# Gathered expert tokens: transposes by TensorE replaced by DMA transposes from the sync engine

**Trace summary.** One profiled execution on the slowest core, in us unless ns is written; L12 is line 12 of the kernel. 1 busy time (PEld: TensorE's weight loads), 2 busy tenths in 40 slices (PEclk: granted clock), 3 DMA queues, 4 the chain that ended last, 5 costly groups with the idle time before them and its releaser, 6 DMA issues.

```text
span 1602.0 us, 35146 instructions
## 1 busy us (share of the span) xinstructions
PE 1156.6 (72%) x9470; PEld 999.8 (62%) x9471; DVE 1070.4 (67%) x1914; ACT 544.4 (34%) x1169; POOL 807.0 (50%) x716
## 2 busy tenths in 40 slices
PE   6588846277999993455576775347999999999900
PEld 6466635235888883444465565324888888888800
DVE  5868779985777773444478879985555555555567
ACT  3367855301222221222366666510222222222200
POOL 1243327605666645777554400223777777777500
PEclk8599965557999996555599995555999999999955
DMA  9011003203555564333211103401232222222289
GB/s 261 17 40 26 26 27 132 92 1 102 167 159 169 162 153 145 105 104 98 66 52 39 40 13 119 144 27 41 85 92 92 89 92 92 92 92 91 76 281 361
DMA packets 133229, 162.62 MB, mean 102 GB/s; under 512 B 36664, under 2 KB 112960, under 8 KB 132928
## 3 DMA queue, kind: packets, MB, share of 16 engines
q1 hardware_dynamic: 106304, 88.67, 17.4%
q0 software_dynamic: 26880, 73.44, 16.6%
HBM read 99.14 MB, written 62.91 MB: 101 GB/s over the span
## 4 chain that ended last, share of the span: by engine, by line
PE 51%; DVE 17%; issue 13%; POOL 8%; DMA 3%; ACT 3%; DVEq 2%; SPq 2%; ACTq 1%; POOLq 0%
PE bank L755 18%; PE bank L769 18%; POOL arena L532 8%; PE bank L729 4%; PE bank L741 4%; DMA arena<-expert_outputs 2%; DVE arena L1135 2%; PE bank L664 2%; DVE X L1042 1%; DVE stats L1047 1%; DVE arena L1143 1%; PE bank L618 1%; DVE arena L1018 1%; PE bank L589 1%; PE bank L653 1%
## 5 line engine op out<-in xcount | busy, mean ns | idle before, releaser
L507 POOL DMA_INDIRECT arena<-split_tokens,gather_row x288 | 298.0, 1035 | 220.2 <-DVE gather_row L1279 96.1
L939 ACT ACTIVATE arena<-bank,b1T 128x256 f32<-128x256 f32 x432 | 173.2, 473 | 522.3 <-PE bank L755 522.3
L769 PE MATMUL bank<-WREG,arena 128*128 x2592 | 306.8, 273 | 9.5 <-issue 4.7
L755 PE MATMUL bank<-arena,WREG 128*128 128x256 f16 x2592 | 310.7, 275 | 0.0
L769 PEld LDWEIGHTS bank<-WREG,arena 128*128 128x128 f16 x2592 | 250.2, 98 | 47.0 <-issue 17.7
L755 PEld LDWEIGHTS bank<-arena,WREG 128*128 x2592 | 249.5, 99 | 28.3
L1291 DVE CAST arena<-arena 128x512 f16<-128x512 f32 (+1 forms) x144 | 83.2, 578 | 238.4 <-ACT arena L939 238.4
L516 POOL DMA_INDIRECT expert_outputs<-arena,scatter_row x144 | 164.9, 1145 | 61.5 <-issue 43.0
L327 DVE SCALAR_TENSOR_TENSOR X<-arena,cols,X 128x256 f32 x256 | 106.5, 480 | 114.4 <-DMA arena<-expert_outputs,pos_i 94.3
L532 POOL DMA_INDIRECT arena<-expert_outputs,pos_i x128 | 122.8, 959 | 62.3 <-issue 40.9
L1293 DVE TENSOR_TENSOR arena<-arena 128x512 f16<-128x512 f32 (+1 forms) x144 | 138.1, 959 | 4.9
(11 more groups left out here) (168 smaller groups left out, 1777.8 us busy)
## 6 DMA issues: line engine op xcount, KB each, us to landing
expert_outputs<-arena SPq DMA_DIRECT2D x72, 256.0 KB, 2.3
split_tokens<-arena SPq DMA_DIRECT2D x32, 512.0 KB, 2.9
arena<-expert_outputs SPq DMA_DIRECT2D x32, 512.0 KB, 8.1
X<-in_x SPq DMA_DIRECT2D x16, 512.0 KB, 6.0
stage_w<-in_L_ffn_W SPq DMA_DIRECT2D x16, 512.0 KB, 4.2
out<-X SPq DMA_DIRECT2D x16, 512.0 KB, 8.1
arena<-split_tokens,gather_row POOLq DMA_INDIRECT x288
arena<-in_adj SPq DMA_DIRECT2D x16, 256.0 KB, 3.0
```

The lines of the kernel that those rows point to most:

```text
L507: nc.gpsimd.indirect_dma_start(out=gat[:, u * 512:(u + 1) * 512], out_offset=None, in_=table[L], in_offset=bass.IndirectOffsetOnAxis(ap=ga ...
L755: last = mm(hb, w1_at(L, e, wh, kc, fc), tT[:, tb:tb + SLOT], start=n == 0, stop=n == 3 * KC - 1)
L769: last = mm(ob[a], hsrc[:, h0:h0 + P], w2_at(L, e, wh, fc), start=fc == 0 and n == 0, stop=fc == FC - 1 and n == 2)
L939: ins = A(hid[:, h0:h0 + SLOT], bank[2 + 2 * (u % 2) + fc // 2][:, (fc % 2) * SLOT:(fc % 2 + 1) * SLOT], ACT.Gelu if L == 0 else ACT.Relu, ...
```

**Starting point.**

| | before |
|---|---|
| median of 3 runs | 1598.31 us (1596.88 to 1599.07) |
| the profiled execution's own time | 1603.73 us |
| its span in the profile | 1602.0 us |
| PE busy | 1156.6 us (72%) |
| DVE busy | 1070.4 us (67%) |
| POOL busy | 807.0 us (50%) |
| ACT busy | 544.4 us (34%) |
| DMA | 162.62 MB, mean 102 GB/s |

**Computes.**

```python
x = x + _L0_gnn_ref(_layernorm(x, axis=-1), adj, W, a)
x = x + _L0_ffn_ref(_layernorm(x, axis=-1), router_w, w1, b1, w2, b2)   # expert width 256, gelu
x = x + _L1_gnn_ref(_layernorm(x, axis=-1), adj, W, a)
x = x + _L1_ffn_ref(_layernorm(x, axis=-1), Wg, bg, bias, W1, b1, W2, b2) # expert width 512, relu

# the experts, in both layers:
for e in range(8):
    h = act(tokens @ w1[e] + b1[e])
    y = h @ w2[e] + b2[e]
    out = out + combine[:, e:e + 1] * y      # combine is zero outside a token's two experts
```

**Patch.** The sync engine issues two DMA transposes for each slot, from the gathered tile in SBUF to the turned tile in SBUF. TensorE's transposes and VectorE's copy are gone. The turned tokens get four buffers in place of two; they lie in `stage_w`, where the experts' weights were staged, so the first of them in a layer waits for the last weight to be split. GpSimd reuses a gathered buffer once its transposes have landed. The first layer's stores stay in the same queue, each behind the transposes of the slot three further on.

```diff
-        tT = carve(2 * 2 * SLOT).bitcast(F16)
+        tT = stage_w[:].bitcast(F16)
...
-                if L == 0:
-                    for s in range(SLOTS):
-                        u = s % SU
-                        sp.wait_ge(o_ev[L], at(s + 1))
-                        sp.dma_start(yslots[s * SLOT:(s + 1) * SLOT, :].rearrange("(a p) d -> p a d", p=P),
-                                     o_sb[:, u * ST * D:(u + 1) * ST * D].rearrange("p (a d) -> p a d", a=ST)).then_inc(stored[u], 16)
-                else:
+                sp.wait_ge(split_done[L], at(2 * E))
+                def turn(s):
+                    u = s % SU
+                    sp.wait_ge(gathered[u], 16 * ST * (TURNS * L + s // SU + 1))
+                    if s >= SU:
+                        sp.wait_ge(h_mm[L], at(s - SU + 1))
+                    for a in range(ST):
+                        q = u * ST + a
+                        sp.dma_start_transpose(
+                            tT[:, u * 4 * SLOT:(u + 1) * 4 * SLOT].rearrange("p (j r) -> p j r", j=4)[:, :, a * P:(a + 1) * P],
+                            gat[:, q * 512:(q + 1) * 512]).then_inc(turned[u], 16)
+
+                def store_slot(s):
+                    u = s % SU
+                    sp.wait_ge(o_ev[L], at(s + 1))
+                    sp.dma_start(yslots[s * SLOT:(s + 1) * SLOT, :].rearrange("(a p) d -> p a d", p=P),
+                                 o_sb[:, u * ST * D:(u + 1) * ST * D].rearrange("p (a d) -> p a d", a=ST)).then_inc(stored[u], 16)
+
+                for s in range(3):
+                    turn(s)
+                for s in range(SLOTS):
+                    if s + 3 < SLOTS:
+                        turn(s + 3)
+                    if L == 0:
+                        store_slot(s)
+
+                if L == 1:
                     load_outputs(sp, L)
...
-                        pool.wait_ge(T_mm[L], at(t // ST - SU + 1))
+                        pool.wait_ge(turned[u // ST], 16 * ST * (TURNS * L + t // SV))
...
-                def turn_over(i, s, u):
-
-
-                    pe.wait_ge(gathered[u % SU], 16 * ST * (TURNS * L + i + u // SU + 1))
-                    for j in range(4):
-                        for a in range(ST):
-                            q = (u % SU) * ST + a
-                            last = nc.tensor.transpose(bank[u % 2][:, (j * ST + a) * (P // 2):(j * ST + a + 1) * (P // 2)].bitcast(F16),
-                                                       gat[:, q * 512 + j * P:q * 512 + (j + 1) * P], ident16[:])
-                    last.then_inc(T_mm[L], 1)
-
-                def hidden(s, u, e):
-
-
-                    loop_wait(pe, T_ev[L], at(s + 1))
+                def hidden(i, s, u, e):
+
+                    loop_wait(pe, turned[u % SU], 16 * ST * (TURNS * L + i + u // SU + 1))
...
-                                tb = ((u % 2) * 4 + yh * KC + kc) * SLOT
+                                tb = ((u % SU) * 4 + yh * KC + kc) * SLOT
...
-                        if more or u + 3 < SU:
-                            turn_over(i, s + 3, u + 3)
                         if more or u + 2 < SU:
-                            hidden(s + 2, u + 2, es[u + 2])
+                            hidden(i, s + 2, u + 2, es[u + 2])
...
-                def copy_T(s, u):
-                    loop_wait(dve, T_mm[L], at(s + 1))
-                    loop_wait(dve, h_mm[L], at(s - 1))
-                    V.tensor_copy(tT[:, (u % 2) * 4 * SLOT:(u % 2 + 1) * 4 * SLOT], bank[u % 2][:].bitcast(F16)).then_inc(T_ev[L], 1)
```

More of the change, by code:

```diff
@@ L185, in build @@
         gathered = [sem(f"gathered_{k}") for k in range(SU)]
+        turned = [sem(f"turned_{k}") for k in range(SU)]
         stored = [sem(f"stored_{k}") for k in range(SU)]
@@ L193, in build @@
             "tables_ready", "neg_ready", "diag_ready", "scaled", "split_done", "x_plus_y")]
-        xT_mm, dot_mm, E_mm, PT_mm, G_mm, H_mm, yT_mm, logit_mm, rank_mm, inv_mm, T_mm, h_mm, o_mm = by_pe = [sem2(n) for n in (
-            "xT_mm", "dot_mm", "E_mm", "PT_mm", "G_mm", "H_mm", "yT_mm", "logit_mm", "rank_mm", "inv_mm", "T_mm", "h_mm", "o_mm")]
+        xT_mm, dot_mm, E_mm, PT_mm, G_mm, H_mm, yT_mm, logit_mm, rank_mm, inv_mm, h_mm, o_mm = by_pe = [sem2(n) for n in (
+            "xT_mm", "dot_mm", "E_mm", "PT_mm", "G_mm", "H_mm", "yT_mm", "logit_mm", "rank_mm", "inv_mm", "h_mm", "o_mm")]
         (E_ev, exp_done, PT_ev, G_ev, xn_half, ER_done, x_copied, xT_ev, y_ready, sd_ready, high_ready, e2_ready, h_act) = by_act = [sem2(n) for n in (
@@ L202, in build @@
         (combined, var_ready, s_ready, sm_ready, xn_ready, post, rinv_ready, rs2_ready, hi_ready, yT_ev, yl_ready, gap_ready,
-         msum_ready, hot_ready, slots_ready, T_ev, h_split, o_ev) = by_dve = [sem2(n) for n in (
+         msum_ready, hot_ready, slots_ready, h_split, o_ev) = by_dve = [sem2(n) for n in (
             "combined", "var_ready", "s_ready", "sm_ready", "xn_ready", "post", "rinv_ready", "rs2_ready", "hi_ready",
-            "yT_ev", "yl_ready", "gap_ready", "msum_ready", "hot_ready", "slots_ready", "T_ev", "h_split", "o_ev")]
+            "yT_ev", "yl_ready", "gap_ready", "msum_ready", "hot_ready", "slots_ready", "h_split", "o_ev")]
         def credit(eng, sems):
@@ L785, in _ @@
                 for s in range(2):
[L786 to L789, removed]
+                    hidden(0, s, s, first[s])
                 with pe.Fori(0, TURNS - 1) as i:
@@ L1314, in experts @@
                         copy_out(s, u, i, es[u])
-                        if more or u + 3 < SU:
-                            copy_T(s + 3, u + 3)
                 dve.wait_ge(b2_in, 16 * (L + 1))
-                copy_T(0, 0)
-                copy_T(1, 1)
-                copy_T(2, 2)
                 cut_hidden(0, 0)
```

**After the run.** Change in run time: +1.2%.

The changed kernel takes 1619.73 us (median of 8 runs, 1610.47 to 1625.9) against 1600.02 us (median of 10 runs, 1596.88 to 1604.86) for the kernel before in the same comparison. The ratio is 1.0121, with a 95% interval of 1.0097 to 1.0146: 1.2% slower, about 20 us. The profiled execution took 1621.99 us, with a span of 1620.2 us, 18.2 us longer than the span before.

What follows compares the result with a forecast made beforehand. It took the DMA engines to bound the first layer's experts and TensorE the second's: 1598 + 72 (first layer) - 40 (second) + 8 (starts) = 1638 us, predicted as 1640 us, range 1515 to 1880 us.

Steps and rivals of the forecast that it cites:

- a loss in the first layer: First layer's experts: DMA transposes cost 1.0 us a slot, 72 us in all.
- a gain in the second: Second layer's experts: DMA needs 4.4 us of the 5.1 us a slot left to TensorE, gaining about 40 us.
- the start: Start of each layer's expert stage: a first transpose ahead of the matmuls adds 4 us each, 8 us together.
- The mechanism of the first layer: First layer's experts: the limit turns from TensorE, 3.2 us a slot, to the DMA engines, 4.2 to 4.6 us.
- The price of a transfer: Each 128x512 f16 transpose: 512 pieces of 256 B at 42 ns, 1.3 us of 16 engines, 2.7 us a slot.
- The prediction's rule: First layer: existing DMA time of 1.9 us plus 2.7 us for transposes, passing 3.2 us, sets the slot's time.
- What TensorE gives back: Both expert stages: removed transposes free 0.61 us a slot, 44 us in each layer if nothing else limits.
- The second layer stays with TensorE: Second layer's experts: 4.4 us of DMA time a slot fits within TensorE's 5.1 us, so TensorE still sets the pace.
- The strongest way to the other side: Transposes as cheap by the byte as other transfers, both layers with TensorE, 1518 us; faster had chance 0.36 overall.

**Why the prediction was wrong.**

The direction was right and the size was not: 1640 us was predicted, 40 us of loss, and about 20 us were measured. It had a loss in the first layer and a gain in the second. The traces have both, +48.4 us where the sum had +76 (72 for the slots and 4 for the start), and -29.7 us where it had -36.

**The mechanism of the first layer, the step that failed.** The prediction said that the first layer would turn from TensorE to its DMA engines, 4.2 to 4.6 us of their time a slot against the 3.2 us that a slot takes. The engines did get busy, 0.93 of the time after 0.60, but they did not set the pace. The slot went from 3.16 to 3.82 us because of the order in the sync engine's queue: the transposes of the slot four further on stand behind the store of this slot, which waits for its outputs. That closes a loop of output copy, store, transpose, landing (3.84 us in one reading of the chain), and matmuls, 14.8 us for four slots there. With the transposes queued one slot earlier, and every instruction and byte the same, the kernel took 1584.07 us in place of 1619.73, and a slot 3.34 us; with them one slot later it took 1710.94 us, a slot 5.09 us, at a DMA share of only 0.63. So the main cause of the measured slowdown is that order: 0.48 us of the 0.65 us that a slot lost. The prediction priced neither that wait nor the sync engine's own issue, 2.5 us of transposes and 0.4 to 0.6 us of a store. Moving the stores to ScalarE's queue, with the transposes left in their place, gave 3.22 us a slot and 1581.04 us. By the traces about 0.12 us of the loss thus go to that issue; between the whole kernels the 3 us are not clear of noise. Halving the bytes of the stores, behind the earlier transposes, took 0.08 us off a slot, which speaks for the issue and against the bytes.

**What still keeps the first layer from a gain.** The prediction was right that this stage leaves TensorE: with its matmuls back to back it would take 2.62 us a slot, and no kernel with DMA transposes in it came below 3.2. With the stores in ScalarE's queue the chain of waits is the ring of the four gathered buffers: a gather may start only when the transposes out of its buffer have landed. In one round a gather landed in 4.2 us and the transposes in 6.0, which with their issues makes 13.0 us for four slots, 3.2 us a slot. This is read from the trace; no run with more buffers tests it. Landings got longer with the load: the median in the chain of waits from 400 to 600 us was 3.2 us at a DMA share of 0.63, 3.9 us at 0.93 and 5.9 us at 1.09. So the DMA engines' load does act on the first layer, through the landings in such loops. Whether the engines themselves were at their limit at 1.09, no run here shows.

**The price of a transfer.** The prediction took 512 pieces of 256 B at 42 ns, 1.3 us of 16 engines. The profile has 544 packets at 21 ns, 0.72 us. The count was near and the price of one was double: 42 ns was the mean of a queue whose packets average 834 B (88.67 MB over 106304). With what the gathers lost, a slot's transposes cost 1.65 us of DMA time in place of 2.7. The Trainium skill ("DMA: Bandwidth & Descriptors", "Latency and other measured facts") gives an effective 261 GB/s, measured on one kernel, for DMA transposes with a non-contiguous middle dimension; an estimate by that figure is 0.50 us for 128 KB. The 0.72 us measured here, beside other traffic, is 182 GB/s, and it stands.

**Two errors against each other.** With the right price the sum of DMA time is 1.9 + 1.65, some 3.55 us a slot, a share of 0.93 at the measured pace. The prediction's rule that such a sum is the slot's time would have given a loss of 0.35 to 0.4 us a slot in the first layer. The kernels with the order mended went below even that, at DMA shares of 1.04 and 1.09, so this share is no ceiling at 1. The order in the queue, which the prediction did not price at all, made the loss larger again.

**What TensorE gives back.** The prediction took 0.61 us a slot, the busy time of eight transposes. That time includes the end of the last one, in which the next matmul already runs. The steady second layer of the kernel before shows it (PE rows of the timeline):

```profile
1202.53 0.61 PE L741 MATMUL bank<-ident,arena 128*128 128x128 f16 x8
1202.98 2.78 PE L755 MATMUL bank<-arena,WREG 128*128 128x256 f16 x24
...
1205.60 2.78 PE L769 MATMUL bank<-WREG,arena 128*128 x24
...
1208.22 0.61 PE L741 MATMUL bank<-ident,arena 128*128 128x128 f16 x8
```

From the start of the transposes to the start of the next matmuls there are 0.45 us. The Trainium skill ("TensorE: Matmul & The Clock Gate", "Step-by-step: what each phase is for") says that matmuls in a stream follow each other at the time of their columns and that the drain of one overlaps the fill of the next; by that the trace agrees, with 0.45 us from start to start of the neighbours for eight transposes that show 0.61 us busy. Measured from output to output, the second layer went from 5.675 to 5.239 us a slot, 0.44 us or 31 us over 71 slots, where the prediction had 40. With DMA transposes in the second layer alone the kernel took 1571.04 us, which shows this gain by itself.

**What held.** The second layer stays with TensorE. Its slots are 5.2 us long and its DMA engines were busy 0.30 of the time, so both the transfers and the sync engine's 2.5 us of issue fit, and it has no stores in that queue. The cost at the start of a stage was smaller than the 4 us predicted for each: from first gather to first output the first layer took 17.9 us after 15.9, the second 20.7 after 19.5. The strongest way to the other side, both layers with TensorE and 1518 us, did not come: even with the order mended the first layer takes 3.2 to 3.3 us a slot.

**What to carry to other kernels.**

When work is handed to a queue that already holds something else, draw the loop through that queue: what the instruction ahead waits for is now waited for by all behind it, and the loop's time over the number of slots that it spans is a floor of its own, beside the sums of busy time. A transfer that only feeds later slots goes ahead of a store that waits for this slot's end; here one slot of lead in the queue was worth 36 us, with the same instructions. And take what an engine gives back from start to start of its neighbours in the trace, not from the busy time of the group.

**What the runs showed of the hardware that was not expected.**

- A DMA transpose of 128x512 f16 from SBUF to SBUF holds the sync engine for 1.27 us (median; 1.19 to 2.08), where a store of 256 KB holds it for 0.36 to 0.59 us. The issue of one takes longer than the 0.72 us that it keeps all 16 DMA engines busy.
- The mean busy share of the DMA engines can stand above 1 in the profile: 1.04 and 1.09 in the two kernels with the order mended. The same bytes moved at 203 GB/s at a share of 0.93 and at 230 GB/s at 1.04.
- A loop of waits costs TensorE its clock too: the granted clock over the first layer's experts was 1.00 before, 0.94 with the loop over four slots and 0.88 over three, and back at 0.99 with the order mended.
